# Gate maxima of batch 0 spread by TensorE, large loads in pieces on SyncE, and a new order of the two mixers' work

### What does this kernel compute?

```python
# mixer a: a recurrence over the 256 tokens with 8 heads; gates in log space
i_pre = soft_cap(x @ Wi.T + bi)              # soft_cap(t) = 15 tanh(t / 15)
f_pre = soft_cap(x @ Wf.T + bf)
def step(carry, inp):
    C, n, m = carry
    q_t, k_t, v_t, i_t, f_t = inp
    m_new = jnp.maximum(f_t + m, i_t)        # the running gate maximum
    f_act = jnp.exp(f_t + m - m_new)
    i_act = jnp.exp(i_t - m_new)
    C = f_act[..., None, None] * C + i_act[..., None, None] * (k_t[..., :, None] * v_t[..., None, :])
    ...
x = _layernorm(x + _L0_attn_ref(x, ...))                        # mixer a
x = _layernorm(x + _L0_xattn_ref(x, ctx_1024, ctx_1024, ...))   # mixer b: cross attention, 16 heads, masked
x = _layernorm(x + _L0_ffn_ref(x, ...))                         # experts, softmax over the 8 batches
x = _layernorm(x + _L1_attn_ref(x, ...))
x = _layernorm(x + _L1_xattn_ref(x, ctx_1024, ...))
x = _layernorm(x + _L1_ffn_ref(x, ...))
```

### What does the change do?

The gate weights and gate tiles are laid out anew (128 partitions, two batches per group of 32), so that a matmul with a column of the identity as its weights can spread a row of g over all partitions; for batch 0 this replaces the store and the fetch. VectorE adds the causal mask while it moves the result out of PSUM, two heads at a time. The fetches of the other batches are cut into four of two heads each and are issued by SyncE, in place of ScalarE. VectorE takes over the zeroing of mixer b's stacks from GpSimd; the zeroing is written as 32-bit words. The weights c_phi and c_b are loaded in four pieces each by SyncE. All numbers in PLACES are new.

```diff
-                self.add(tag, "c_phi", [P, 2048])
-                self.add(tag, "c_b", [P, 16, D])
+                self.add(tag, "c_phi", [P, 2048], pieces=4)
+                self.add(tag, "c_b", [P, 16, D], pieces=4)
...
-        self.w, self.heads = w, B * 8
-        rows = self.heads
-        self.wg, self.gb = sc.sb("wg", [P, 2, B, rows]), sc.sb("gb", [rows, 2])
+        self.w, self.rows = w, P
+        rows = self.rows
+        self.wg, self.gb = sc.sb("wg", [P, 2, 2, B * 8]), sc.sb("gb", [rows, 2])
...
+    def row(self, b):
+        return 32 * (b // 2) + 8 * (b % 2)
...
-        for i in range(B // 2):
-            for b in (i, i + B // 2):
-                if i % 2 == 0:
-                    pe.wait_ge(xT_in[b // 2], 16)
+        for early in (0, B // 4):
+            for n in (early, early + 1):
+                pe.wait_ge(xT_in[n], 16)
             for k in range(2):
-                for b in (i, i + B // 2):
-                    rows = slice(32 * (2 * b // B), 32 * (2 * b // B) + 32)
-                    mm = pe.matmul(G[rows, k, :], self.wg[:, k, b, rows], xT[:, b, :], start=i == 0,
-                                   stop=i == B // 2 - 1, skip_group_check=True)
+                for i in range(2):
+                    for n in (early, early + 1):
+                        mm = pe.matmul(G[32 * n:32 * n + 32, k, :], self.wg[:, k, i, 0:32], xT[:, 2 * n + i, :],
+                                       start=i == 0, stop=i == 1, skip_group_check=True)
...
 PLACES = {
-    "a.gates0": (10, 12, 23, 39, 82, 110, 124, 165,), "g.first0": (11,),
-    "g.loads0": (0,), "g.masks0": (17,), "g.context0": (73,), "g.x0": (16,), "g.phi1": (89,), "g.phi0": (221,),
+    "a.gates0": (16, 19, 50, 95, 199, 226, 265, 375,), "a.gates1": (1, 32, 63, 97, 202, 218, 278, 346,),
+    "a.gates2": (4, 42, 62, 105, 144, 212, 282, 342,), "a.gates3": (43, 44, 46, 85, 164, 219, 229, 362,),
+    "g.first0": (18,), "g.first1": (21,), "g.first2": (23,), "g.first3": (27,),
+    "g.loads0": (64,), "g.masks0": (37,), "g.context0": (129,), "g.x0": (2,), "g.phi4": (259,), "g.phi2": (310,),
+    "g.phi3": (335,), "g.phi1": (396,), "g.phi6": (439,), "g.phi7": (459,), "g.phi5": (499,), "g.phi0": (507,),
...
 # SyncE: the order of the first loads, and what moves over from ScalarE
-                sp.dma_start(gates.wg[:], w["a_wg"]).then_inc(gates.w_in, 16)
-                for n in (2, 1, 3):
+                sp.dma_start(gates.wg[:], w["a_wg"][:, :, 0:2, :]).then_inc(gates.w_in, 16)
+                for n in (1, 2, 3):
                     load_xT(n)
...
+                def maxima_of_gates(b, n):
+                    if b == 0:
+                        return
+                    sp.wait_ge(gates.stored, 16)
+                    if b >= NW:
+                        wait_bank_free(sp, "a.outputs", b - NW)
+                    first = gates.row(b) + 2 * n
+                    g = gates.g_dram[first:first + 2, :].unsqueeze(0)
+                    sp.dma_start(W[b % NW][:, 2 * n:2 * n + 2, 0:S], g.broadcast_to([P, 2, S])).then_inc(g_in[b % NW], 16)
+
+                def load_c(b, n):
+                    held.load_one(sp, "c", n)
...
 # GpSimd
-                    pool.memset(t[:], 0.0).then_inc(zeroed, 1)
+                    pool.memset(t[:].bitcast(I32), 0).then_inc(zeroed, 1)
...
-                    for t in (none, *bq, *bk):
-                        pool.memset(t[:], 0.0).then_inc(zeroed, 1)
...
 # ScalarE
-                def maxima_of_gates(b, n):
-                    ...
-                    act.dma_start(W[b % NW][:, :, 0:S], g.broadcast_to([P, NH, S])).then_inc(g_in[b % NW], 16)
-
-                def first_maxima(b, n):
-                    act.wait_ge(gates.stored, 16)
-                    g = gates.g_dram[rows_of(0), :].unsqueeze(0)
-                    act.dma_start(W[0][:, :, 0:S], g.broadcast_to([P, NH, S])).then_inc(g_in[0], 16)
...
 # VectorE
+                for t in (none, *bq, *bk):
+                    dve.memset(t[:].bitcast(I32), 0).then_inc(b_zeroed, 1)
...
-                def causal(b, n):
-                    ...
-                    dve.tensor_tensor(W[0][:, :, dst], W[0][:, :, src],
-                                      future[:, :].unsqueeze(1).broadcast_to([P, NH, P]), ALU.add)\
-                        .then_inc(arg_first, 1)
+                def first_maxima(b, n):
+                    if n == 0:
+                        dve.wait_ge(weights_in, WEIGHTS_IN)
+                        dve.wait_ge(future_set, 1)
+                    src, done = take(dve, f"g.first{n}", 0)
+                    g = src.rearrange("p (h q) -> p h q", h=2)
+                    heads = slice(2 * n, 2 * n + 2)
+                    dve.tensor_tensor(W[0][:, heads, S:S + P], g[:, :, P:S],
+                                      future[:, 0:P].unsqueeze(1).broadcast_to([P, 2, P]), ALU.add)
+                    dve.tensor_tensor(W[0][:, heads, 0:S], g,
+                                      future[:, :].unsqueeze(1).broadcast_to([P, 2, S]), ALU.add).then_inc(done, 1)
...
 # TensorE
+                def first_maxima(b, n):
+                    if n == 0:
+                        held.wait(pe, "shared")
+                        pe.wait_ge(gates.g_done, 1)
+                    dst, done = fill(pe, f"g.first{n}", 0)
+                    for i in range(2):
+                        h = gates.row(0) + 2 * n + i
+                        mm = pe.matmul(dst[:, i * S:(i + 1) * S], ident[0:32, h:h + 1].broadcast_to([32, P]),
+                                       gates.g[0:32, :], start=True, stop=True)
+                    mm.then_inc(done, 1)
```

More of the change, by code:

```diff
@@ L128, in __init__, with add @@
         self.full = {tag: self.sc.sem(f"{tag}_in") for tag in self.loads}
-    def add(self, tag, name, shape, dt=F32, spread=False):
+    def add(self, tag, name, shape, dt=F32, spread=False, pieces=1):
         self.tiles[name] = self.sc.sb(name, shape, dt)
         src = self.w[name].partition_broadcast(P) if spread else self.w[name]
-        self.loads.setdefault(tag, []).append((self.tiles[name], src))
+        loads = self.loads.setdefault(tag, [])
+        if pieces == 1:
+            loads.append((self.tiles[name], src))
+            return
+        n = shape[1] // pieces
+        for at in range(0, shape[1], n):
+            loads.append((self.tiles[name][:, at:at + n], src[:, at:at + n]))
     def __getitem__(self, name):
@@ L527, in projections @@
     def projections(self, banks):
-        return banks[0:self.heads].rearrange("p (k n) -> p k n", k=2)[:, :, 0:S]
+        return banks[0:self.rows].rearrange("p (k n) -> p k n", k=2)[:, :, 0:S]
+    def row(self, b):
+        return 32 * (b // 2) + 8 * (b % 2)
     def by_token(self, banks):
-        return banks[:, 0:2 * TT * self.heads].rearrange("p (k t n) -> p k t n", k=2, t=TT)
+        return banks[:, 0:2 * TT * self.rows].rearrange("p (k t n) -> p k t n", k=2, t=TT)
     def clear(self, dve):
@@ L539, in project @@
         pe.wait_ge(self.w_in, 16)
-        for i in range(B // 2):
-            for b in (i, i + B // 2):
-                if i % 2 == 0:
-                    pe.wait_ge(xT_in[b // 2], 16)
+        for early in (0, B // 4):
+            for n in (early, early + 1):
+                pe.wait_ge(xT_in[n], 16)
             for k in range(2):
-                for b in (i, i + B // 2):
-                    rows = slice(32 * (2 * b // B), 32 * (2 * b // B) + 32)
-                    mm = pe.matmul(G[rows, k, :], self.wg[:, k, b, rows], xT[:, b, :], start=i == 0,
-                                   stop=i == B // 2 - 1, skip_group_check=True)
+                for i in range(2):
+                    for n in (early, early + 1):
+                        mm = pe.matmul(G[32 * n:32 * n + 32, k, :], self.wg[:, k, i, 0:32], xT[:, 2 * n + i, :],
+                                       start=i == 0, stop=i == 1, skip_group_check=True)
         mm.then_inc(self.projected, 1)
     def scale(self, dve, banks):
-        dve.wait_ge(self.bias_in, 16)
+        dve.wait_ge(self.bias_in, 32)
         dve.wait_ge(self.projected, 1)
@@ L583, in turn @@
                 mm = pe.transpose(self.by_token(banks)[:, k, tt, :], src[:, tt * P:(tt + 1) * P],
-                                  ident[0:self.heads, 0:self.heads])
+                                  ident[:, :])
         mm.then_inc(self.turned, 1)
@@ L607 @@
 PLACES = {
[33 rows of a table removed]
[37 rows of a table added]
 }
 MASKED_BY_PE = 2
-RING_USES = {"a.outputs": [""], "a.by_token": [""], "a.qk": [""], "a.values": [""], "a.turn": [""], "a.result": [""],
+RING_USES = {"g.first": [""], "a.outputs": [""], "a.by_token": [""], "a.qk": [""], "a.values": [""], "a.turn": [""], "a.result": [""],
              "b.x_turn": [""], "b.turn_x": [""], "b.max_row": [""], "b.by_token": ["0", "1"], "b.q": [""], "b.k": [""], "b.value": [""],
@@ L683, in mixers @@
         wqk, wvo, wout = sc.sb("wqk", [P, P]), sc.sb("wvo", [P, 2 * D]), sc.sb("wout", [P, D])
```

(58 more changed lines are left out.)

### What does the profiler show before the change?

The page is one execution under the profiler, slowest core; times in us unless marked ns, Lnnn a source line. Parts: engine busy times, 40 slices in busy tenths (PEclk is TensorE's granted clock), DMA queues, the critical chain, the costliest instruction groups (busy, mean ns, idle before and its releaser), DMA issues. The chain is left out here.

```text
span 489.1 us, 9798 instructions; the slowest of 8 cores (476.2 to 489.1 us)
## 1 busy us (share of the span) xinstructions
PE 393.9 (81%) x3432; PEld 232.8 (48%) x3432; DVE 349.7 (72%) x1011; ACT 234.4 (48%) x474; POOL 219.4 (45%) x292
## 2 busy tenths in 40 slices
PE   4425574878898989899998899899989696977884
PEld 1312252243344544354445787788867532543343
DVE  0634876879989999988834499998985269964713
ACT  1028764457887677576676143344333112501241
POOL 6949764757664421202112299888886100000000
PEclk9665598899999999999999899999999888998889
DMA  8577237913333112202000631111111020011000
GB/s 182 175 196 231 84 94 195 231 39 108 103 99 86 45 45 66 56 23 66 2 3 1 197 92 44 44 46 44 52 56 35 11 65 2 7 28 32 2 1 11
DMA packets 45688, 35.51 MB, mean 73 GB/s; under 512 B 5820, under 2 KB 42286, under 8 KB 45256
## 3 DMA queue, kind: packets, MB, share of 16 engines
q1 hardware_dynamic: 35144, 23.58, 18.2%
q10 hardware_dynamic: 10496, 11.31, 7.9%
HBM read 23.06 MB, written 0.20 MB: 48 GB/s over the span
## 5 line engine op out<-in xcount | busy, mean ns | idle before, releaser
L1195 DVE CUSTOM_DVE_ANT_0 m_masked<-m_ring,m_maskq 128x256 bf16<-128x256 f32 x192 | 68.2, 419 | 4.2 <-PE m_ring L1346 3.3
L1066 ACT ACTIVATE m_E<-m_Sc 128x1024 f32<-128x1024 f32 x64 | 62.0, 1019 | 17.8 <-PE m_Sc L1380 17.6
L420 PE MATMUL c_L<-held_c_phi,xT 128*128 128x128 f32 x512 | 63.9, 280 | 0.9 <-PEq L791 0.9
L420 PEld LDWEIGHTS c_L<-held_c_phi,xT 128*128 128x128 f32 x512 | 62.6, 196 | 3.5 <-issue 1.1
L325 ACT ACTIVATE c_E<-c_L 128x1024 f32<-128x1024 f32 x32 | 32.8, 1024 | 52.2 <-PE c_L L431 50.2
L998 ACT ACTIVATE m_W<-m_W,m_bs 128x128 f32<-128x128 f32 (+1 forms) x128 | 45.6, 441 | 5.3 <-DVE m_W L1109 4.2
L362 DVE TENSOR_REDUCE c_M<-c_L 128x128 bf16<-128x1024 f32 x32 | 38.7, 1208 | 12.5 <-PE c_L L420 12.5
L293 POOL TENSOR_TENSOR c_half_sum<-c_E 128x512 f32<-128x512 f32 x32 | 40.7, 1271 | 12.4 <-ACT c_E L325 10.5
L916 POOL TENSOR_TENSOR m_W<-m_W,m_future 128x256 f32<-128x256 f32 x56 | 38.8, 727 | 5.0 <-DMA m_W<-gates_g_dram 5.0
L1380 PE MATMUL m_Sc<-m_maskk,held_identb 128*128 128x512 bf16 x128 | 38.7, 384 | 0.0
L1346 PE MATMUL m_ring<-m_bk,m_bq 64*128 64x256 bf16 x256 | 25.1, 276 | 10.4 <-ACT m_bparts L1029 3.4
(11 more groups left out here) (300 smaller groups left out, 811.3 us busy)
## 6 DMA issues: line engine op xcount, KB each, us to landing
m_W<-gates_g_dram ACTq DMA_DIRECT2D x8, 1024.0 KB, 7.4
c_We<-in_c_W SPq DMA_DIRECT2D x16, 256.0 KB, 2.7
m_bq<-m_bparts SPq DMA_DIRECT2D x48, 64.0 KB
m_bk<-m_bparts SPq DMA_DIRECT2D x48, 64.0 KB
m_aq<-m_aparts SPq DMA_DIRECT2D x48, 32.0 KB, 2.4
m_ak<-m_aparts SPq DMA_DIRECT2D x48, 32.0 KB, 2.3
xT<-in_xT SPq DMA_DIRECT2D x4, 256.0 KB, 6.6
x_all<-in_x SPq DMA_DIRECT2D x1, 1024.0 KB, 7.0
```

Of the source, the lines that this page charges most:

```text
L420: mm = pe.matmul(L[:, u % RING, b, :], xT[:, b, tt * P:(tt + 1) * P], phi[:, c * P:(c + 1) * P], start=b % 4 == 0, stop=True, skip_group_c ...
L1066: act.activation(E[:, (2 * g + kt) % 4, :, :], Sc[:, i, :].rearrange("p (j q) -> p j q", j=GJ), ACT.Exp, scale=SCALE).then_inc(pair_free[i ...
L1195: ins = dve.tensor_tensor_reduce(masked[:, at, c, :], src[:, c * S:(c + 1) * S], maskq[:, qt], 1.0, -3e38, ALU.add, ALU.max, mx[:, qt, col ...
```

### How long did it take before?

| | before |
|---|---|
| median of 3 runs | 488.39 us (487.24 to 489.43) |
| profiled execution: time / span of the slowest core | 490.88 us / 489.1 us |
| spans of the eight cores | 476.2 to 489.1 us |
| PE busy | 393.9 us (81%) |
| DVE busy | 349.7 us (72%) |
| ACT busy | 234.4 us (48%) |
| POOL busy | 219.4 us (45%) |
| moved by DMA | 35.51 MB |

### What did the forecast say?

The prediction took latency to bound the opening, with batch 0 waiting for its gate maxima through DRAM. Its sum was 6 + 1 + 1, less 1 for SyncE's issues: 7 us gained, giving 481.5 us, range 471 to 491.

### Faster or slower?

Run time went down by 1.3%.

| | before | after |
|---|---|---|
| ratio of the time, 95% interval | 1 | 0.9869 (0.9832 to 0.9907) |
| time | 488.39 us | 482.0 us (0.9869 x 488.39) |
| profiled execution: time / span of the slowest core | 490.88 / 489.1 us | 482.4 / 480.6 us |
| spans of the eight cores | 476.2 to 489.1 us | 475.2 to 480.6 us |
| mean of the eight spans | 482.5 us | 477.3 us |

The changed kernel is 6.4 us faster (4.5 to 8.2). In four of the changed kernel's six executions one die or both were granted a lower clock and took longer, so the ratio rests on the two others (482.40 and 483.34 us) and not on its median of all six, 491.62 us.

What follows compares the result with a forecast made beforehand.

Steps and rivals of the forecast that it cites:

- The opening is bound by latency: Until 50 us: TensorE works only 20 us and VectorE 19 us, while batch 0 waits for its gate maxima.
- spreading takes 12 us off batch 0's first product: Batch 0's opening: eight small matmuls and eight additions replace the DRAM trip; first product near 26 us, not 37.9.
- The smaller gate weights give perhaps 1 us: First loads: gate weights shrink from 512 to 128 KB, perhaps 1 us more.
- VectorE takes GpSimd's zeroing into its gaps: Opening: GpSimd loses 11.2 us of zeroing two stacks; VectorE, at work 8.8 of its first 25 us, does it.
- VectorE stands at the masks until about 37 us: After batch 0's scores: mask loads queue behind maxima fetches on SyncE, so batch 0's heads are read 6 us earlier, not 12.
- the 6 us of the sum: Head start expected at the reading of batch 0's heads, entered as 6 us of the predicted gain.
- What was won in front is kept behind: After the opening: engines are nearly full, so the gain in front is kept but not enlarged.
- Pieces of the large loads +1 us: Loads of 1 MB: splitting them and spreading them out gains perhaps 1 us.
- 28 more issues on SyncE -1 us: SyncE's queue: 28 more issues take 1 us off the gain.
- the strongest way to the other side: SyncE waits at maxima loads for buffers, delaying second-mixer stacks; about 1 us in eight batches eats the gain, 492 us.

### Why was the prediction right in its number, and wrong in the path behind it?

The kernel took 0.9869 of its time before, 482.0 us; forecast were 481.5 us, 471 to 491. **The main cause** is a head start of batch 0 that the new order lets through: 10.6 us at its first score product (25.2 against 35.8 us, means of the cores), 5.1 us at the reading of batch 1's heads (55.5 against 60.6) and 6.4 us at the mixers' end (256.6 against 263.0). A head start alone is not enough. The same head start with the old order behind it took 0.9994 (0.9957 to 1.0031) of the time before and kept 2.5 us at the mixers' end. And with a late batch 0 the new order loses: with batch 0's maxima through DRAM beside eight other fetches, product at 41.6 us, it took 1.0134. What the new order is worth with the product of the kernel before was not run; estimates from these runs put it between nothing and 2.6 of the 6.4 us.

The head start need not come from the spreading. The spreading alone, put into the kernel before, took 1.0033: the product came no more than 0.6 us earlier. And the new order with batch 0's maxima still through DRAM, but fetched ahead of the others, product at 31.1 us, took 0.9896 (0.9862 to 0.9930), which overlaps the changed kernel's 0.9869 (0.9832 to 0.9907). So most of the gain is had without the spreading, once the fetch for batch 0 goes first, and what the spreading adds to it is 2.1 us at the mixers' end, not clear of noise in the time.

- *The opening is bound by latency, and spreading takes 12 us off batch 0's first product, to near 26 us.* Right in its size: 26.5 against 37.9 us in the slowest cores. The additions took 0.42 and 0.68 us, 4.4 us together (forecast 0.3 and 0.6, which make 3.6 and not the 3.7 of the text). The eight matmuls stand in the trace as sixteen records, 5.4 us busy, where eight at 544 ns are 4.4 us, and the first two heads were ready 3.7 us after the scan, not 2 to 3. The prediction credited the spreading; the run with the spreading alone shows that it is the spreading together with ScalarE's order. Where ScalarE still had two batches' values and one batch's parts ahead of batch 0's exponentials, it idled 9.28 us on TensorE and started them at 34.6 us.
- *The smaller gate weights give perhaps 1 us.* About so: in the mean of the cores VectorE took up the projections 1.4 us earlier (13.3 against 14.7 us), though in the two slowest cores there is no difference (14.51 against 14.46). Nine kernels with the new loads have 12.8 to 13.8 us there. The change also gave the first loads a new order, and the weights' size was not run alone. The maxima came 2.4 us earlier (17.3 against 19.7), the other 1.0 us because the scaling of the gates took 0.43 us and not 1.44.
- *VectorE takes GpSimd's zeroing into its gaps.* Right, and at the marks worth more than the nothing it stood for in the sum. With the zeroing back on GpSimd the biases of batch 0's exponentials stood behind it and came 3.8 us later, the product came 3.3 us and the mixers' end 2.3 us later, and the ratio was 0.9895 (0.9820 to 0.9970), not clear of the changed kernel's 0.9869. On VectorE the two stacks' zeroing took 5.5 us in place of GpSimd's 11.2, written as 32-bit words. By the Trainium skill, page "VectorE: DVE Perf Modes", section "Zero memsets can be issued as uint32 (trn2)", a memset takes a cycle for each element whatever its type, so zeros over 2-byte elements are better written by VectorE as 32-bit words. The traces agree as far as they go: VectorE took 912 ns for 1024 words and zeroed no 2-byte values, and GpSimd took 951 ns for 1024 elements, fp32 or bf16, and 1895 ns for 2048 of bf16.
- *VectorE stands at the masks until about 37 us, and this halves the head start to 6 us.* **This is the step that failed.** The stand was there (7.36 us, until 39.4) and the heads were read 6.0 us earlier, but neither sets the gain. With the masks' loads issued before the fetches the stand was gone and the heads came no earlier (40.1 against 39.9 us), since ScalarE reached batch 0's outputs only behind batch 1's exponentials. With the outputs ahead of those too the heads came at 35.6 us, and the end did not move (0.9869, mixers' end 256.3). That the 6 us of the sum hit the measured 6.4 is luck: the reading of batch 0's heads lies on no path that sets the end. What does count is the reading of batch 1's heads. The changed kernel and its five variants in the same order take 200.8 to 201.8 us from there to the mixers' end, wherever the product came (25.2 to 41.6 us), and batch 1's maxima still go through DRAM and GpSimd.
- *What was won in front is kept behind.* Only by the new order, to which the sum gave no term. With the old order, 6.2 us at the first heads were 5.1 at batch 3's, 3.5 at batch 4's, 2.2 at batch 5's and 2.5 at the mixers' end. The loss falls between 86 and 129 us, and the engines were not full there: from 90 to 125 us VectorE was busy for 27.9 us in the mean of the cores, against 30.4 in the kernel before and 31.3 in the changed one. One stand is seen in its trace, 4.03 us at batch 4's scores behind other matmuls; that such stands make up the whole loss is not shown.
- *Pieces of the large loads +1 us, 28 more issues on SyncE -1 us.* Neither was run alone in the new order, so two terms of the sum stay open. In the old order the fetches of the maxima on SyncE cost 33 us (1.0660 against 0.9979), which is the strongest way to the other side that the prediction named, SyncE standing at a fetch whose buffer is not free: 37.8 us of waits there. The changed kernel's trace has no such wait among SyncE's larger ones; its only one at the fetches is 3.5 us for the store of the maxima. So the order had to change for the fetches to move. The price that the prediction put on it does not add up: 1 us in each of eight batches eats the gain of 7 and leaves 489.5 us, not 492.
- *Left open:* of the 6.4 us at the mixers' end 5.2 arrive in the mean of the spans. From the first reduction of the expert layer to its first residual sum the changed kernel takes 110.4 us against 108.4 (means of the cores). The nine other kernels lie between 108.7 and 111.4 us there, so this may be no more than the scatter of single executions. No run was made on it.

The slowest core gained more than the mean (480.6 against 489.1 us, the mean 477.3 against 482.5). Before, the cores fell into two groups at the first product, 32.9 to 34.9 us and 36.1 to 38.8 us, and the four slowest spans were those of the late group. After, the product lies between 23.6 and 26.5 us in all. But that this narrowed the spans is not shown: with the masks' loads early the product lay between 24.8 and 29.0 us, without a fetch for batch 0, and the spans of the cores still ran from 473.8 to 482.3 us.

### What carries over to other kernels?

A wait taken out of the opening of a kernel whose engines walk fixed orders is worth what the next fixed position lets through: look, on each engine, at which piece of work stands ahead of the one released, and reorder with the change, or it may win nothing (here 1.0033 for the operation alone and 0.9994 for the opening alone, against 0.9869 with the order fitted to it). Price a head start at several marks down the kernel, not at the first one that it improves. A transfer that must wait for a free buffer belongs on a queue where nothing urgent stands behind it, or has to be placed where its buffer is sure to be free.

### What did the runs show of the hardware?

The scaling of the gates on VectorE, one instruction of 64 x 512 fp32 values, took 2.09 us in the kernel before and 0.43 us in the changed one, on 128 x 512. Its timeline before, and GpSimd's of the same core:

```profile
16.09 2.09 DVE L571 TENSOR_SCALAR gates_gate<-gates_gate 64x512 f32<-64x512 f32 x1 [0.77 <-ACT gates_gate L561]
```

```profile
14.35 5.57 POOL L874 MEMSET m_bq<- 128x2048 bf16 x3
```

It starts at 16.09 us, as the second of the three zeroings begins (16.10 to 17.90 us in the trace), and ends at 18.18 us, 0.28 us after it. With the zeroing back on GpSimd the same instruction started on the slowest core at 14.98 us, inside a short zeroing (14.90 to 15.21 us) and ahead of the long ones, and took 0.52 us. The other cores say the same. It took 0.52 to 2.14 us in the kernel before and 0.52 to 2.12 with the zeroing back, and on all sixteen cores it ended 0.27 to 0.28 us after the end of a zeroing. In the changed kernel, where no zeroing of GpSimd ran at that time, it took 0.43 us on every core. That fits a wait for the zeroing that is running, and not a slower pace beside it. By the Trainium skill, page "SBUF — State Buffer", section "Who interferes with whom", VectorE in its two-port modes and GpSimd take a shared pair of ports for a whole instruction, and the other blocks; these numbers agree.

A broadcast of 1 MB from DRAM, issued by ScalarE beside eight others of 256 KB issued by SyncE, took 18.2 us to land; issued by SyncE ahead of those it took 8.0 us, and in the kernel before 7.4 us (median). With the first of these the kernel was 1.3% slower than the kernel before, with the second 1.0% faster.

TensorE was granted 0.50 of its full clock from 25 to 50 us on the changed kernel's slowest core, its lower level of 1.2 GHz for the whole stretch, after 0.91 in the 25 us before, in which it was busy for 15.2 us; the kernel before was granted 0.63 there. In the means of the cores it was 0.54 with 12.3 us busy in the changed kernel, 0.66 with 8.4 us in the kernel before, and 0.51 with 5.6 us where batch 0 waited for its broadcast of 18.2 us. So the fuller opening ran at a lower clock than that of the kernel before, but so did a still emptier one.
